# Router and time-step products of a batch in four column groups of 256 tokens, expert counts from bfloat16 tables

## The chip, the cores and the metric

The kernel runs on one core of one Trainium2 chip. The metric is the device time of one execution in microseconds (us), the median of a few runs. The engines are named as in the profile: PE is the matrix engine (TensorE), PEld its weight loads, DVE is VectorE, ACT is ScalarE, POOL is GpSimd, SP issues most of the DMAs.

## The reference

Four sequences of 1024 tokens with 256 channels pass through four residual layers, each on the layer norm of what came before it:

```python
x = L0_attn_a_query
x = x + _L0_attn_a_ref(_layernorm(x), ...)   # 16 heads of 16 channels over 1024 tokens
x = x + _L0_ffn_ref(_layernorm(x), ...)      # mixture of 8 experts, one per token, and a shared expert
x = x + _L0_attn_b_ref(_layernorm(x), ...)   # Mamba-2 block: projection, convolution, chunked scan, gate
x = x + _L0_ffn_ref(_layernorm(x), ...)      # the same mixture again
```

Two small products matter here. The router of a mixture multiplies each token's 256 channels by a 256 x 8 matrix; the token goes to the expert with the largest of its 8 values:

```python
logits = x @ router_w
expert_idx = jnp.argmax(logits, axis=-1)
score = jax.nn.sigmoid(jnp.max(logits, axis=-1))
...
dt = zxbcdt[..., D_INNER + CONV_DIM:]        # the last 4 columns of u @ W_in.T: a time step per head
dt = jax.nn.softplus(dt + dt_bias)
```

## The kernel before, in words

Each engine has its own program, written out by hand in the order in which the engine works; semaphores tie them together. There is no scheduler, so the order on an engine is the order of the code. Tokens are held as 32 tiles of 128 (8 tiles to a batch, 4 batches). `XNT` holds the normalized input turned round, channels on the partitions (two halves, `kt`) and tokens along the free dimension.

Attention takes about the first 888 us. Then come, each a function with the same name on several engines:

- **The output projection with the first mixture's norm and router.** PE multiplies one tile of attention output (L1250, L1258), DVE adds it to `X` and takes the norm's statistics, PE turns the normalized tiles round (L1093), ACT copies them to `XNT` (L827). When a batch of 8 tiles is in `XNT`, `rows_transposed` (L1275) multiplies the router's matrix by it: the weights are padded to 32 columns, so the result is 32 rows of 1024 tokens. They are put in two column groups of the array, 512 tokens in each, both in bank 6 of PSUM. ACT copies them to `LGT` (L899). `rows_back` (L1285) turns `LGT` back with four matmuls against a few columns of the identity, so that tokens lie on the partitions, in bank 7.
- **The mixture.** DVE reads the logits into `L` (L1763) and makes one-hot tables of the chosen expert (`OH`, L1773). PE multiplies `OH` by a triangle of ones (`tri_lt`, L1349) and by ones (L1350), which gives each token its place within its tile and each tile's counts. DVE works out every token's row (L1778 to L1849). Meanwhile PE computes the shared expert (`gate_up` L1294 and L1299, `down` L1340), then POOL gathers tokens by expert (L714), PE computes 39 expert tiles (L1388, L1398) and POOL scatters the results (L719). DVE adds them (L1899).
- **The Mamba block.** While DVE still adds the last batches, PE computes `rows_transposed` of each batch with `wdt`, the columns of the time steps (`normalized`), and `rows_back`; DVE makes the time steps from them (`time_steps`, L1978). Then per batch come convolution, gate and `mix_batch`, a loop over 8 chunks between PE, ACT, DVE and POOL. From the second batch on, `mix_batch` also holds `rows_transposed` and `rows_back` of the batch before, for the second mixture's router; the last batch's stand after the loop (at about 1586 us).
- **The second mixture**, as the first.

In all, `rows_transposed`, the copy to `LGT` and `rows_back` run twelve times: 4 for the first router, 4 for the time steps, 4 for the second router. The counts run twice. A float32 matmul of this code appears in the trace as two records.

Of the kernel before, what the change touches and what calls it, by code (L numbers as in the profile page):

```python
# [16 lines left out]
ALU = mybir.AluOpType  # L17
# [7 lines left out]
P = 128  # L25
# [24 lines left out]
PAD = 3  # L50
# [134 lines left out]
def build(nc, x, w_qk, w_v, w_proj, b_proj, w_router, w_gu, w_down, ws_gate, ws_up, ws_down,  # L185
          w_conv_in, w_z, w_dt, w_taps, b_taps, dt_bias, a_log, d_skip, norm_w, w_out, out):
    ctx = ExitStack()
    with ctx:
        def sb(name, shape, dt=F32, stack=ctx):
            return stack.enter_context(nc.sbuf_tensor(name, shape, dt))  # L190
# [24 lines left out]
        tri_le = sb("tri_le", [P, P])  # L215
        tri_lt = sb("tri_lt", [P, P])
        tri_gt = sb("tri_gt", [P, P])
# [47 lines left out]
        XN = sb("XN", [P, LN_SLOTS, D])  # L265
        LGT = sb("LGT", [2 * FEW, 512])
        L = sb("L", [P, NT, NE])
# [19 lines left out]
        BEST = sb("BEST", [P, NT], stack=moe)  # L287
        OH = sb("OH", [P, NT, NE], stack=moe)
        TE = sb("TE", [P, NE, NT], stack=moe)
# [10 lines left out]
        EIDC = sb("EIDC", [P, MT], stack=moe)  # L300
        EID = sb("EID", [P, MT], I32, stack=moe)
        SCORE = sb("SCORE", [P, NT], stack=moe)
        SRS = sb("SRS", [P, NT], stack=moe)
# [9 lines left out]
        TIT = sb("TIT", [P, NT, 2, MT], BF16, stack=moe)  # L313
        PTILE = sb("PTILE", [P, NT], stack=moe)
        PROW = sb("PROW", [P, NT], stack=moe)
        IDXF = sb("IDXF", [P, MT], stack=moe)
        IDX = sb("IDX", [P, MT], I32, stack=moe)
        OWN = sb("OWN", [P, MT], stack=moe)
        IDY = sb("IDY", [P, MT], I32, stack=moe)
# [244 lines left out]
        def _(pool):  # L564
# [54 lines left out]
            def split(n, half, use):  # L619

                cols = slice(half * HALF, half * HALF + HALF)
                pool.wait_ge(misc_free, use + 1)
                pool.tensor_tensor(HML[:, 1, cols], R[:, :], zeros[:, :], ALU.add).then_inc(mid_done, 1)  # L623
                pool.wait_ge(mid_done, n * 2 + half + 1)
                pool.tensor_tensor(HML[:, 2, cols], R[:, :], HML[:, 1, cols], ALU.subtract).then_inc(split_done, 1)
# [22 lines left out]
            split(1, 0, 6)  # L648
            split(1, 1, 7)
            pool.memset(ones[:, :], 1.0).then_inc(tri_ready, 1)  # L650
            pool.wait_ge(tri_ready, 1)
            for tri, op, sign in ((tri_le, ALU.is_ge, 1), (tri_lt, ALU.is_gt, 1), (tri_gt, ALU.is_gt, -1)):
                pool.affine_select(out=tri[:, :], in_=ones[:, :], compare_op=op, fill=0.0, base=0,
                                   pattern=[[sign, P]], channel_multiplier=-sign).then_inc(tri_ready, 1)
            pool.wait_ge(tri_ready, 4)

# [152 lines left out]
        def _(act):  # L809
# [85 lines left out]
            def rows_transposed_out(use, b):  # L895
                act.wait_ge(rowsT_ready, transposed_before(use, b) + 1)
                if use * NB + b > 0:
                    act.wait_ge(rows_ready, use * NB + b)
                act.activation(LGT[:, :], ps[0:2 * FEW, 6, :], ACT.Copy).then_inc(rowsT_out, 1)  # L899

# [181 lines left out]
        def _(pe):  # L1082
# [182 lines left out]
            def columns(b, g):  # L1265

                return ds(b * XCOLS + (PAD + g * 512), 512)

            def rows_transposed(use, weight, b):

                if transposed_before(use, b) > 0:
                    pe.wait_ge(rowsT_out, transposed_before(use, b))
                for kt in range(KT):
                    for s in range(2):
                        mm = pe.matmul(ps[s * FEW:(s + 1) * FEW, 6, :], weight[:, kt, :], XNT[:, kt, columns(b, s)],  # L1275
                                       start=(kt == 0), stop=(kt == KT - 1))
                mm.then_inc(rowsT_ready, 1)

            def rows_back(rows, place):

                pick = ident[0:2 * FEW, 0:2 * FEW].rearrange("p (s c) -> p s c", s=2)[:, :, 0:rows]
                at = place * TB * rows
                to = ps[:, 7, at:at + TB * rows].rearrange("p (s r c) -> p s r c", s=2, r=4)
                for r in range(4):
                    mm = pe.matmul(to[:, :, r, :], LGT[:, r * P:(r + 1) * P], pick, start=True, stop=True)  # L1285
                mm.then_inc(rows_ready, 1)
# [23 lines left out]
            def mixture(n):  # L1310
# [34 lines left out]

                pe.wait_ge(tri_ready, 4)
                pe.wait_ge(route, n * ROUTE_STEPS + 5)
                flat = OH[:, :, :].rearrange("p t e -> p (t e)")
                pe.matmul(ps[:, 6, 0:NT * NE], tri_lt[:, :], flat, start=True, stop=True)  # L1349
                pe.matmul(ps[:, 6, NT * NE:2 * NT * NE], ones[:, :], flat, start=True, stop=True).then_inc(count_ready, 1)  # L1350

# [223 lines left out]
        def _(dve):  # L1575
# [128 lines left out]

            dve.wait_ge(tri_ready, 1)
            dve.tensor_tensor_scan(COUNT[:, :], ones[:, :], zeros[:, 0:P], 0.0, ALU.add, ALU.add).then_inc(table_step, 1)
            dve.memset(ENDS[:, 0:1], 0.0).then_inc(table_step, 1)
            dve.wait_ge(tri_ready, 4)
            dve.tensor_reduce(PINDEX[:, :], tri_gt[:, :], AX.X, ALU.add).then_inc(table_step, 1)
# [498 lines left out]
```

## Time and profile before

| what | value |
|---|---|
| median of 3 runs | 1790.37 us (1787.8 to 1790.6) |
| the profiled execution | 1797.4 us, its span 1795.7 us |
| mean granted TensorE clock in it | 0.978 of full |
| PE busy | 1705.5 us, 95% of the span, 8930 matmul records |
| DVE busy | 1245.9 us, 69% |
| ACT busy | 939.2 us, 52% |
| POOL busy | 547.5 us, 30% |
| chain that ended last, by engine | PE 77%, POOL 7%, issue 6%, DVE 5%, ACT 2%, DMA 1% |

The profiled execution took 1797.4 us, of which 1.7 us lie outside the span; it is 7 us (0.4%) above the median of the runs. A row of the chain gives the stretch that a piece of work holds of the path that ended last; a row of the timeline gives start, duration, engine, line, operation and, in brackets, how long the engine was idle before it and what released it. In the trace's time the attention ends near 888, the first mixture's early part runs from 956 to 1012, its experts to 1130, the Mamba block to 1576, the second mixture to the end.

### The profile page before, as it was taken

How to read it: one execution, taken by the hardware profiler on the slowest of the kernel's cores; microseconds unless marked ns; L12 is line 12 of the kernel's file. 1: busy time of each engine (PE TensorE's matmuls, PEld its weight loads, DVE VectorE, ACT ScalarE, POOL GpSimd, SP SyncE). 2: the span in 40 equal slices, each digit the busy share in tenths (PEclk: the TensorE clock that was granted, in tenths of full speed). 3: DMA queues.
4: the chain of work that ended last, by engine and by line, in shares of the span. 5: the costliest groups of instructions: out<-in, count | busy, mean ns of one | idle time of the engine just before them, and what ended most of it. 6: DMA issues, size and time to landing. Idle time of an engine off the chain costs nothing.

```text
span 1795.7 us, 27223 instructions
## 1 busy us (share of the span) xinstructions
PE 1705.5 (95%) x8930; PEld 870.5 (48%) x8931; DVE 1245.9 (69%) x2382; ACT 939.2 (52%) x1871; POOL 547.5 (30%) x743
## 2 busy tenths in 40 slices
PE   6999999999999999999998999988999999989998
PEld 3233243333423333322364799544646474646995
DVE  5888888888798878888265434666675867764334
ACT  1377767777677766777732233245363637323331
POOL 3123112321113112100414376112525160634761
PEclk8799999999999999999999999898999999999999
DMA  2222213102222110220412222400000000043226
GB/s 97 54 33 37 36 36 60 29 15 30 60 37 36 37 30 8 36 37 2 158 60 92 76 92 88 132 18 1 1 7 1 6 1 24 1 165 105 91 88 203
DMA packets 68367, 95.14 MB, mean 53 GB/s; under 512 B 11514, under 2 KB 53371, under 8 KB 67996
## 3 DMA queue, kind: packets, MB, share of 16 engines
q1 hardware_dynamic: 58994, 71.85, 16.2%
q0 software_dynamic: 7488, 20.46, 3.7%
q8 instruction: 68, 1.11, 0.3%
q10 hardware_dynamic: 1770, 1.33, 0.2%
q14 instruction: 47, 0.39, 0.1%
HBM read 44.13 MB, written 22.81 MB: 37 GB/s over the span
## 4 chain that ended last, share of the span: by engine, by line
PE 77%; POOL 7%; issue 6%; DVE 5%; ACT 2%; DMA 1%; SPq 1%; DVEq 0%; POOLq 0%; ACTq 0%
PE ps L1160 14%; PE ps L1133 14%; PE ps L1148 12%; PE ps L1388 4%; PE ps L1480 3%; PE ps L1113 3%; PE ps L1470 3%; PE ps L1340 3%; PE ps L1294 3%; PE ps L1299 2%; POOL experts_y L719 2%; PE ps L1398 2%; POOL XR L714 2%; POOL G L764 1%; PE ps L1258 1%
## 5 line engine op out<-in xcount | busy, mean ns | idle before, releaser
L1648 DVE TENSOR_REDUCE MX<-ps 128x1 f32<-128x512 f32 x1024 | 644.8, 684 | 62.2 <-PE ps L1133 54.8
L873 ACT ACTIVATE PB<-ps 128x512 f32<-128x512 f32 x1024 | 543.7, 599 | 221.9 <-PE ps L1148 221.1
L1133 PE MATMUL ps<-KS,QS 96*128 96x512 bf16 x1024 | 400.1, 392 | 5.5 <-DVE MX L1648 3.2
L1148 PE MATMUL ps<-QS,KS 99*128 99x512 bf16 x1024 | 346.7, 380 | 2.3 <-ACT PB L873 2.3
L1160 PE MATMUL ps<-PB,VQ 128*32 128x512 f32 x2048 | 273.5, 605 | 0.1
L1133 PEld LDWEIGHTS ps<-KS,QS 96*128 96x128 bf16 x1024 | 99.2, 97 | 309.0 <-DVE MX L1648 240.4
L1148 PEld LDWEIGHTS ps<-QS,KS 99*128 99x128 bf16 x1024 | 99.6, 98 | 125.3 <-ACT PB L873 56.2
L1388 PE MATMUL ps<-XRT,WT 128*128 128x128 f32 x1248 | 153.7, 277 | 3.2 <-DVE WT L1888 3.2
L1388 PEld LDWEIGHTS ps<-XRT,WT 128*128 128x128 f32 x1248 | 147.1, 193 | 3.7 <-issue 2.1
L714 POOL DMA_INDIRECT XR<-experts_x,IDX x78 | 80.1, 1027 | 84.7 <-PE ps L1379 66.9
L1894 DVE TENSOR_TENSOR HT<-ps,SGR 128x256 f32<-128x256 f32 x78 | 33.1, 425 | 96.6 <-ACT SGR L953 96.6
L719 POOL DMA_INDIRECT experts_y<-YS,IDY x78 | 79.8, 1023 | 35.3 <-issue 20.0
L1160 PEld LDWEIGHTS ps<-PB,VQ 128*32 128x32 f32 x2048 | 40.4, 108 | 102.8 <-ACT PB L873 86.9
L1936 DVE SCALAR_TENSOR_TENSOR XC<-XPRE,taps,XC 128x1024 f32<-128x1024 f32 x60 | 76.0, 1284 | 15.8 <-ACT XC L984 14.3
L623 POOL TENSOR_TENSOR HML<-R,zeros 128x512 bf16<-128x512 f32 x30 | 38.3, 1275 | 159.5 <-DVE R L1626 159.5
L953 ACT ACTIVATE SGR<-ps 128x256 f32<-128x256 f32 x78 | 30.0, 384 | 107.3 <-PE ps L1388 107.3
L1888 DVE COPY WT<-ARENA 128x1024 f32 x78 | 54.7, 702 | 41.6 <-issue 41.4
L638 POOL TENSOR_TENSOR NMP<-NM,zeros 128x16 bf16<-128x16 f32 x32 | 7.1, 222 | 245.0 <-DVE NM L1654 245.0
L1021 ACT ACTIVATE XN<-G 128x512 f32<-128x512 f32 x32 | 20.2, 632 | 116.4 <-POOL G L764 116.4
L1398 PE MATMUL ps<-WD,HT 128*128 x312 | 80.5, 380 | 0.3 <-DVE HT L1894 0.3
L631 POOL TENSOR_TENSOR VQ<-VS,zeros 128x512 f32<-128x512 f32 x16 | 20.3, 1268 | 183.2 <-PE ps L1160 97.4
L1480 PE MATMUL ps<-XNT,wci 128*128 128x512 f32 x160 | 71.0, 596 | 4.0 <-ACT XPRE L979 4.0
(249 smaller groups left out, 2509.2 us busy)
## 6 DMA issues: line engine op xcount, KB each, us to landing
QS<-HML SPq DMA_DIRECT2D x192, 64.0 KB, 2.7
KS<-HML SPq DMA_DIRECT2D x90, 128.0 KB, 4.6
ARENA<-in_w_gu SPq DMA_DIRECT2D x16, 512.0 KB, 6.8
experts_x<-XS SPq DMA_DIRECT2D x16, 512.0 KB, 2.9
XS<-experts_y SPq DMA_DIRECT2D x16, 512.0 KB, 5.1
XIN<-in_x SPq DMA_DIRECT2D x16, 256.0 KB, 3.9
X<-in_x SPq DMA_DIRECT2D x4, 1024.0 KB, 10.0
WD<-in_w_down SPq DMA_DIRECT2D x2, 2048.0 KB, 9.0
```

The source lines that it names most:

```text
L714: pool.indirect_dma_start(XR[:, t % 4, :], None, xs_dram, bass.IndirectOffsetOnAxis(IDX[:, t:t + 1], 0)).then_inc(xr_in[t % 4], 16)
L719: pool.indirect_dma_start(ys_dram, bass.IndirectOffsetOnAxis(IDY[:, y:y + 1], 0), YS[:, y % Y_SLOTS, :], None).then_inc(y_stored[y % Y_SLO ...
L873: act.activation(PB[:, ks % 2, m, :], ps[:, (step * QH + m) % SCORE_BANKS, :], ACT.Exp, scale=float(HD) ** -0.5).then_inc(exp_done, 1)
L1133: pe.matmul(ps[:, ROW_BANK + unit % ROW_BANKS, :], QS[0:ROWS, q % STACKS, half, m, qt * P:(qt + 1) * P], KS[0:ROWS, q % STACKS, m, kh * HA ...
L1148: pe.matmul(ps[:, n % SCORE_BANKS, :], KS[0:SROWS, slot, m, kt * P:(kt + 1) * P], QS[0:SROWS, slot, half, m, :], start=True, stop=True).th ...
L1160: mm = pe.matmul(ps[32 * m:32 * m + 32, 6, :], VQ[:, j % 2, kt, m, :], PB[:, ks % 2, m, :], start=(kt == 0), stop=(kt == TB - 1))
L1388: mm = pe.matmul(ps[:, 2 + v, m * P:(m + 1) * P], WT[:, v, kt, m * P:(m + 1) * P], XRT[:, v, kt, :], start=(kt == 0), stop=(kt == KT - 1))
L1398: mm = pe.matmul(ps[:, 6 + v, 0:D], HT[:, v, ft, :], WD[:, ds(e, 1), ft, :].rearrange("p a f -> p (a f)"), start=(ft == 0), stop=(ft == FT ...
L1480: mm = pe.matmul(ps[:, k % 2, :], wci[:, kt, CT_ORDER[ct], :], XNT[:, kt, ds(b * XCOLS + (PAD + half * 512), 512)], start=(kt == 0), stop= ...
L1648: dve.tensor_reduce(MX[:, g % 2, n:n + 1], ps[:, ROW_BANK + unit % ROW_BANKS, :], AX.X, ALU.max).then_inc(max_taken, 1)
L1888: dve.tensor_copy(WT[:, u % 2, :, :].rearrange("p k f -> p (k f)"), WGU[:, ds(e, 1), :, :].rearrange("p a k f -> p (a k f)")).then_inc(wt_ ...
L1936: dve.scalar_tensor_tensor(XC[:, tile, :], XPRE[:, ct % 2, k:k + S], taps[:, tile, k:k + 1], XC[:, tile, :], ALU.mult, ALU.add).then_inc(t ...
```

## The change

`rows_transposed` now uses four column groups with 256 tokens in each, so that the result takes all 128 partitions and 256 columns of bank 6 instead of 64 partitions and 512 columns. A call has eight float32 matmuls of 256 columns instead of four of 512. ACT copies 128 x 256 elements instead of 64 x 512. `rows_back` needs two matmuls over 128 partitions instead of four over 64. `OH`, the triangle `tri_lt` and a new table of ones, `ones_bf`, are bfloat16, so that the counts are two bfloat16 matmuls. POOL sets one more table at the start. A few small tables change place in memory.

```diff
-        tri_lt = sb("tri_lt", [P, P])
+        tri_lt = sb("tri_lt", [P, P], BF16)
+        ones_bf = sb("ones_bf", [P, P], BF16)
...
-        LGT = sb("LGT", [2 * FEW, 512])
+        LGT = sb("LGT", [P, S // 4])
...
-        OH = sb("OH", [P, NT, NE], stack=moe)
+        OH = sb("OH", [P, NT, NE], BF16, stack=moe)
...
+            pool.memset(ones_bf[:, :], 1.0).then_inc(tri_ready, 1)
             pool.memset(ones[:, :], 1.0).then_inc(tri_ready, 1)
...
-                act.activation(LGT[:, :], ps[0:2 * FEW, 6, :], ACT.Copy).then_inc(rowsT_out, 1)
+                act.activation(LGT[:, :], ps[:, 6, 0:S // 4], ACT.Copy).then_inc(rowsT_out, 1)
...
                 for kt in range(KT):
-                    for s in range(2):
-                        mm = pe.matmul(ps[s * FEW:(s + 1) * FEW, 6, :], weight[:, kt, :], XNT[:, kt, columns(b, s)],
+                    for s in range(4):
+                        mm = pe.matmul(ps[s * FEW:(s + 1) * FEW, 6, 0:S // 4], weight[:, kt, :],
+                                       XNT[:, kt, b * XCOLS + PAD + s * S // 4:b * XCOLS + PAD + (s + 1) * S // 4],
                                        start=(kt == 0), stop=(kt == KT - 1))
...
-                pick = ident[0:2 * FEW, 0:2 * FEW].rearrange("p (s c) -> p s c", s=2)[:, :, 0:rows]
+                pick = ident[:, :].rearrange("p (s c) -> p s c", s=4)[:, :, 0:rows]
                 at = place * TB * rows
-                to = ps[:, 7, at:at + TB * rows].rearrange("p (s r c) -> p s r c", s=2, r=4)
-                for r in range(4):
+                to = ps[:, 7, at:at + TB * rows].rearrange("p (s r c) -> p s r c", s=4, r=2)
+                for r in range(2):
                     mm = pe.matmul(to[:, :, r, :], LGT[:, r * P:(r + 1) * P], pick, start=True, stop=True)
...
-                pe.matmul(ps[:, 6, NT * NE:2 * NT * NE], ones[:, :], flat, start=True, stop=True).then_inc(count_ready, 1)
+                pe.matmul(ps[:, 6, NT * NE:2 * NT * NE], ones_bf[:, :], flat, start=True, stop=True).then_inc(count_ready, 1)
```

On PE, at the end of the output projection and the start of the first mixture, the program before reads as follows (a row is a line, an operation, its output and inputs, and the output's partitions and columns; `x4` are four in a row as the code issues them):

```order
L1093 MATMUL ps<-ident,XN 128x128 x4
L1275 MATMUL ps<-XNT,wrouter 32x512 x4
L1093 MATMUL ps<-ident,XN 128x128 x4
L1285 MATMUL ps<-ident,LGT 128x2x8 x4
L1294 MATMUL ps<-XNT,wsg 128x512 x2
L1299 MATMUL ps<-XNT,wsu 128x512 x2
L1093 MATMUL ps<-ident,XN 128x128 x12
L1275 MATMUL ps<-XNT,wrouter 32x512 x4
L1285 MATMUL ps<-ident,LGT 128x2x8 x4
```

The same place of PE's program after the change, where the lines have moved by two or three:

```order
L1095 MATMUL ps<-ident,XN 128x128 x4
L1277 MATMUL ps<-XNT,wrouter 32x256 x8
L1095 MATMUL ps<-ident,XN 128x128 x4
L1288 MATMUL ps<-ident,LGT 128x4x8 x2
L1297 MATMUL ps<-XNT,wsg 128x512 x2
L1302 MATMUL ps<-XNT,wsu 128x512 x2
L1095 MATMUL ps<-ident,XN 128x128 x12
L1277 MATMUL ps<-XNT,wrouter 32x256 x8
L1288 MATMUL ps<-ident,LGT 128x4x8 x2
```

Nothing has moved past anything: the order of the rows is the same, and two of them have other shapes and counts. The program of PE has 3071 rows before and after.

On ACT, at the same place, the copy to `LGT` stands between the same two neighbours before and after:

```order
L827 ACTIVATE XNT<-ps 128x2x256
L899 ACTIVATE LGT<-ps 64x512
L827 ACTIVATE XNT<-ps 128x2x256
L906 ACTIVATE SG<-ps 128x512
L827 ACTIVATE XNT<-ps 128x2x256 x3
L899 ACTIVATE LGT<-ps 64x512
L926 ACT_TABLE_LOAD
```

The same of ACT after the change:

```order
L829 ACTIVATE XNT<-ps 128x2x256
L901 ACTIVATE LGT<-ps 128x256
L829 ACTIVATE XNT<-ps 128x2x256
L908 ACTIVATE SG<-ps 128x512
L829 ACTIVATE XNT<-ps 128x2x256 x3
L901 ACTIVATE LGT<-ps 128x256
L928 ACT_TABLE_LOAD
```

Only the shape of the copy differs. The programs of DVE and of SP have the same rows, and POOL's has one more (the new `memset`).

## Rows read from the trace of the kernel before

**Rows 1.** Chain that ended last, 912 to 991: start us, us, engine, output, line.

```profile
912.64 1.84 PE ps L1275 x8
914.48 0.37 PE ps L1250 x2
...
917.24 0.99 PE ps L1285 x8
...
920.98 0.22 PE ps L1250 x2
...
942.71 1.94 PE ps L1275 x8
944.67 0.60 ACT LGT L899
945.31 1.06 PE ps L1285 x8
...
960.38 0.43 PE ps L1350 x2
...
990.45 0.46 PE ps L1363 x8
```

**Rows 2.** Groups of instructions by line and shape: busy us, mean ns of one.

```profile
L1275 PE MATMUL ps<-XNT,wrouter 128*32 128x512 f32 x64 | 15.3, 598 | 2.0 <-ACT XNT L827 1.5 <-ACT XNT L1000 0.5
```

**Rows 3.** Timeline of PE in attention: start us, us, engine, line, operation.

```profile
500.82 0.60 PE L1148 MATMUL ps<-QS,KS 99*128 99x512 bf16 x2
...
502.04 1.06 PE L1160 MATMUL ps<-PB,VQ 128*32 128x512 f32 x8
503.04 0.39 PE L1133 MATMUL ps<-KS,QS 96*128 96x512 bf16 x1
```

**Rows 4.** Timeline of ACT in the output projection.

```profile
907.69 0.38 ACT L892 ACTIVATE cT<-ps 128x256 f32<-128x256 f32 x1 [0.37 <-PE ps L1250]
```

**Rows 5.** Timeline of DVE in the first mixture's routing.

```profile
964.34 0.69 DVE L1725 TENSOR_TENSOR HS<-ps,SG 128x512 f32<-128x512 f32 x1 [0.81 <-PE ps L1299]
```

**Rows 6.** Timeline from the first mixture's end to the time steps, 1152 to 1211.

```profile
1152.70 3.63 PE L1275 MATMUL ps<-XNT,wdt 128*32 128x512 f32 x8 [0.75 <-ACT XNT L827]
...
1164.22 0.69 DVE L1725 TENSOR_TENSOR HS<-ps,SG 128x512 f32<-128x512 f32 x1 [1.22 <-issue]
...
1176.56 1.38 DVE L1590 TENSOR_SCALAR XN<-X,MV,RS 128x256 f32<-128x256 f32 x4 [2.99 <-PE ps L1093]
...
1188.54 2.96 DVE L1590 TENSOR_SCALAR XN<-X,MV,RS 128x256 f32<-128x256 f32 x8
...
1190.72 1.28 PE L1093 MATMUL ps<-ident,XN 128*128 128x128 f32 x8 [0.33 <-DVE XN L1590]
...
1203.45 1.39 DVE L1590 TENSOR_SCALAR XN<-X,MV,RS 128x256 f32<-128x256 f32 x4 [4.99 <-PE ps L1093]
...
1210.67 0.29 DVE L1978 TENSOR_TENSOR RA<-ps,dtb 128x128 f32<-128x128 f32 x1 [2.00 <-PE ps L1285]
```

**Rows 7.** Busy time per stretch: PE, PEld, DVE, ACT, POOL, then granted clock (PEclk).

```profile
1147.60:1157.80 10.20, 9.00 (x26) 4.36 (x27) 9.50 (x34) 2.98 (x5) 0.00 (x0) 0.50 0.16 54
...
1342.00:1350.00 8.00, 6.81 (x51) 5.17 (x51) 5.58 (x15) 2.89 (x8) 5.65 (x9) 1.00 0.01 2
1436.00:1444.00 8.00, 6.76 (x38) 5.14 (x39) 4.25 (x11) 1.37 (x4) 5.03 (x7) 0.79 0.00 0
```

**Rows 8.** Timeline in the mix loop of the second batch, and one row of the third.

```profile
1338.53 1.16 PE L1433 MATMUL ps<-XRW,MTM 128*128 128x128 f32 x8 [1.00 <-DVE MTM L2047]
...
1345.60 0.69 DVE L2055 TENSOR_TENSOR T<-ps,SM 128x512 f32<-128x512 f32 x1 [0.53 <-PE ps L1442]
...
1347.09 1.27 POOL L764 TENSOR_TENSOR G<-Y,ARENA 128x512 f32<-128x512 f32 x1 [0.27 <-DVE Y L2060]
...
1441.16 0.69 DVE L2055 TENSOR_TENSOR T<-ps,SM 128x512 f32<-128x512 f32 x1 [2.04 <-PE ps L1442]
```

**Rows 9.** Chain that ended last, the second mixture's last router batch.

```profile
1586.52 1.94 PE ps L1275 x8
```

More of the change, by code:

```diff
@@ L301, in build @@
         EID = sb("EID", [P, MT], I32, stack=moe)
+        PTILE = sb("PTILE", [P, NT], stack=moe)
+        PROW = sb("PROW", [P, NT], stack=moe)
+        IDXF = sb("IDXF", [P, MT], stack=moe)
+        OWN = sb("OWN", [P, MT], stack=moe)
         SCORE = sb("SCORE", [P, NT], stack=moe)
@@ L313, in build @@
         TIT = sb("TIT", [P, NT, 2, MT], BF16, stack=moe)
-        PTILE = sb("PTILE", [P, NT], stack=moe)
-        PROW = sb("PROW", [P, NT], stack=moe)
-        IDXF = sb("IDXF", [P, MT], stack=moe)
         IDX = sb("IDX", [P, MT], I32, stack=moe)
-        OWN = sb("OWN", [P, MT], stack=moe)
         IDY = sb("IDY", [P, MT], I32, stack=moe)
@@ L649, in _ @@
             split(1, 1, 7)
+            pool.memset(ones_bf[:, :], 1.0).then_inc(tri_ready, 1)
             pool.memset(ones[:, :], 1.0).then_inc(tri_ready, 1)
-            pool.wait_ge(tri_ready, 1)
-            for tri, op, sign in ((tri_le, ALU.is_ge, 1), (tri_lt, ALU.is_gt, 1), (tri_gt, ALU.is_gt, -1)):
-                pool.affine_select(out=tri[:, :], in_=ones[:, :], compare_op=op, fill=0.0, base=0,
+            pool.wait_ge(tri_ready, 2)
+            for tri, full, op, sign in ((tri_le, ones, ALU.is_ge, 1), (tri_lt, ones_bf, ALU.is_gt, 1), (tri_gt, ones, ALU.is_gt, -1)):
+                pool.affine_select(out=tri[:, :], in_=full[:, :], compare_op=op, fill=0.0, base=0,
                                    pattern=[[sign, P]], channel_multiplier=-sign).then_inc(tri_ready, 1)
-            pool.wait_ge(tri_ready, 4)
+            pool.wait_ge(tri_ready, 5)
             def normalize_ahead(b, k):
@@ L1344, in mixture @@
                 gate_up(n, 1, 0)
-                pe.wait_ge(tri_ready, 4)
+                pe.wait_ge(tri_ready, 5)
                 pe.wait_ge(route, n * ROUTE_STEPS + 5)
@@ L1702, in _ @@
                             normalize_context(q - 1 if ks == 1 else q, arg)
-            dve.wait_ge(tri_ready, 1)
+            dve.wait_ge(tri_ready, 2)
             dve.tensor_tensor_scan(COUNT[:, :], ones[:, :], zeros[:, 0:P], 0.0, ALU.add, ALU.add).then_inc(table_step, 1)
             dve.memset(ENDS[:, 0:1], 0.0).then_inc(table_step, 1)
-            dve.wait_ge(tri_ready, 4)
+            dve.wait_ge(tri_ready, 5)
             dve.tensor_reduce(PINDEX[:, :], tri_gt[:, :], AX.X, ALU.add).then_inc(table_step, 1)
```

## The prediction

> **What bounds the kernel now.** I read the chain that ended last first, because a saving is worth something only where the changed instructions stand on it. It is a chain of PE for three quarters of the span, so the question for each of the twelve calls is whether PE waits for something else soon after. In the output projection the chain goes straight through the changed work: a router product holds 1.84 us of it, the turning back 0.99 us [rows 1]. In the third and fourth batch the copy to `LGT` is on it too, between the two: 1.94, 0.60 and 1.06 us in a row [rows 1]. Each of the two count matmuls holds 0.43 us [rows 1]. Then I read the timeline of each place where a call stands, for the idle time of the engines behind it. That tells how much of a saving each wait can take before another engine ends last [rows 5, 6, 8].
>
> **The products.** A router product is eight records of about 598 ns [rows 2], and yet all eight hold only 1.84 us: two column groups run side by side. What four groups cost is in attention, where L1160 does the same with four: float32, 32 columns of weights in each group, four different inputs of 512 columns, one bank. Its eight records take 1.00 us from their start to the next matmul (502.04 to 503.04) [rows 3]. So eight records go in two rounds of four there and in four rounds of two here. The difference of 0.84 us is two rounds, 0.42 us a round, and 1.00 - 0.84 = 0.16 us is fixed. The changed product has sixteen records of half the length: four rounds of four, 0.21 us each, so 0.84 + 0.16 = 1.00 us. It saves **0.84 us**.
>
> The bounds: nothing, if half-length records no longer overlap four at a time; and on the other side two more groups cannot do better than halve the 1.84, 0.92 us. A pace of issue could bind before the array does, since sixteen loads and sixteen matmuls must leave in 0.84 us. The nearest row is L1363, eight pairs in 0.46 us, 57 ns a pair [rows 1]; sixteen would take 0.92 us, which with 0.16 fixed makes 1.08 and saves 0.76. I take 0.84, as L1160 is the nearest in kind, and keep 0 and 0.92.
>
> A page speaks against halving the columns: the Trainium skill, "TensorE: Matmul & The Clock Gate", section "Wait — 56ns, not 53.3ns?", says that with hardware decode off each matmul costs some 62 ns of its sequencer, whatever its length. By that (an estimate) sixteen records would need 0.99 us and the product 1.15, a saving of 0.69. The 57 ns of the row above hold a weight load as well, so this trace does not show that cost.
>
> **The turning back.** 0.99 us for eight records of 128 weight columns; half of them 0.50 us. The transposes behind it hold 0.37 us after a change of the array's shape and 0.22 us in steady running [rows 1]. The rows stand over 64 partitions now and over 128 afterwards, as their neighbours do, so I count the 0.15 as saved too: **0.65 us**. Where the copy is awaited, half of 1.06 and 0.15: 0.68 us. Lower bound 0.50 (the shape costs remain); upper 0.65 + 0.15, were there a cost in front of it as well.
>
> **The copy.** 0.60 us for 512 columns [rows 1]; a copy of 128 x 256 takes 0.38 [rows 4]. **0.21 us** where PE waits for it, nothing elsewhere.
>
> **The counts.** Two float32 matmuls of 256 columns, 0.86 us. In attention the second of two bfloat16 matmuls of 512 columns ends 0.22 us after the first (0.60 for both, 0.38 for one) [rows 3]; 256 columns are 0.11 and two are 0.22. It saves **0.64 us** in each mixture. Behind it, DVE's chain waits 0.81 us for the following gate at 964.34 [rows 5], so 0.64 passes through. DVE writes and reads `OH` in bfloat16 in two operations a mixture. Nothing in the trace has this shape. They have 256 columns; a product of 512 takes 0.69 us [rows 5], 256 some 0.35 (an estimate), and should the narrow type double or halve that, the four move by 1.4 us at most in all. I take nothing.
>
> **Where it counts.** *Output projection and routing, first mixture:* all is on PE's chain. Two batches at 0.84 + 0.65 = 1.49, two at 0.84 + 0.21 + 0.68 = 1.73, the counts 0.64: 7.1 us. After that PE, DVE and POOL follow each other through the experts, each released by the one before, so the whole shift goes on to 1148.
>
> *Time steps, four calls.* The first product takes 3.63 us, as the clock was granted at half (0.50) in that stretch, from 1147.6 to 1157.8 [rows 6, 7]. Its saving is twice as long there, but the gate behind it then runs more of its time at half; I count 0.84. DVE waits 1.22 us for that gate [rows 6], so it passes. The turning back of batch 0 (0.65) passes as DVE waits 2.99 us for the transposes behind it [rows 6]. Batch 1 is lost: DVE works from 1176.56 on the taps and the experts' rows, and when it comes to normalize batch 2 at 1188.54 it has waited for nobody, and PE already waits 0.33 us for it at 1190.72 [rows 6]. Those 1.49 us become PE's wait. Batch 2 passes: DVE waits 4.99 us for PE behind it, more than 1.49. Batch 3 passes: with its copy 1.73, less than the 2.00 that DVE waits [rows 6]. Sum 0.84 + 0.65 + 1.49 + 1.73 = 4.7 us.
>
> *The router inside the mix loop, three calls.* The product is hidden: PE waits 1.00 us for DVE right after it [rows 8]. The turning back is not: DVE waits 0.53 us for PE two steps on, but POOL's gate product behind that waits only 0.27 us [rows 8]; from there POOL's own work sets the loop. 3 x 0.27 = 0.8 us.
>
> *The last router batch and its counts:* the same chain as in the fourth batch [rows 9], 1.73 + 0.64 = 2.4 us.
>
> Sum 7.1 + 4.7 + 0.8 + 2.4 = **15.0 us**. The profiled execution would go from 1797.4 to 1782.4 us. The median of the runs lies 7.0 us below that execution; I take the saving from it: 1790.4 - 15.0 = **1775.4 us**. The new table of POOL is set once, early in attention, which PE and DVE pace; I cost it at nothing, and without that cover at less than the 1.27 us that POOL takes for four times the columns [rows 8].
>
> **The rivals.**
>
> *The products do not get shorter (1782).* If four short groups do not run side by side, the eight products that count (4 + 3 + 1) lose 0.84 each: 15.0 - 6.7 = 8.3 us saved, 1782.1. L1160 speaks against it; that its records are twice as long speaks a little for it. 0.10.
>
> *The savings stop where they first meet another engine (1781).* Only the first mixture's part and the last batch's get through, 7.1 + 2.4 = 9.5 us, 1780.9. For it: in the Mamba block the engines take turns every few microseconds, and DVE's waits there are small. Against it: three of the four waits of the time steps are longer than what is taken from them. 0.12.
>
> *More is saved (1771).* In the third batch's mix loop DVE waits 2.04 us where it waits 0.53 in the second [rows 8]; there the clock fell (0.79 in that stretch against 1.00) [rows 7]. The fourth batch looks like the third. Should these two falls go away with the shifted phase, 2 x 1.5 us are saved, and with batch 1 of the time steps (1.5) the time would be 1770.9. 0.08.
>
> *Slower: the clock falls more often.* The change takes work from PE between waits and leaves the waits, and two of them grow (0.33 us at 1190.72 becomes 1.8, 1.00 us at 1338.53 becomes 1.8). A stretch of PE-paced work at half clock takes twice its time: the product at 1152.70 takes 3.63 instead of 1.84 [rows 1, 6]. The gain of 15.0 us is gone when 15 us of PE's work that now runs at full clock runs at half; the place would be the end of the output projection from 937 on and the time steps, where the small waits are. At 20 us of such work the time is 1795. Against it: around the waits of 1.00 and 0.53 us in the second batch's mix loop the clock stayed at full (1.00) [rows 7, 8], and elsewhere waits shrink. The page named above, section "HAM oscillation — how this bites in real kernels", holds that bursts of matmuls with waits between them lose the clock again and again. 0.04.
>
> *No change.* POOL's scatter and gather and the DMAs behind them could take the first mixture's 7.1 us back, if they were bound by something that does not shift; with the time steps lost as well, under 3.6 us would be left. I see no such thing: the gathers wait for DVE's tables. 0.04.
>
> **How the numbers follow.** My forecast has 0.62. Its own range is 1773 to 1778, from the turning back (some ten calls, 0.15 each, 1.5 us), DVE's narrow type (1.4 us) and the runs' scatter of 1.4 us. The range that leaves out 0.18 takes in the second and third rival: **1771 to 1782**. Measurements of this kernel tell a change from none beyond about 0.2%, 3.6 us. Faster by more: 0.62 + 0.10 + 0.12 + 0.08 = 0.92; same 0.04; slower 0.04.
>
> **What would show it.** The sixteen records of a product start in bunches of four, and it holds about 1.00 us; two rows of turning back hold 0.5 us and the transposes behind them 0.22; each count 0.11 us. PE's wait before 1190 grows to about 1.8 us, and DVE's waits of 1.22, 4.99 and 2.00 us shrink by 0.8, 1.5 and 1.7. The product in the mix loop is shorter and PE's wait behind it longer. I am wrong if products hold 1.8 us still, if the granted clock shows more stretches at half, or if the expert part of the first mixture starts less than 6 us sooner.

## The result, and the profile after

The changed kernel takes **1777.15 us**, the median of 4 runs (1773.55 to 1778.35), against 1790.48 us (4 runs, 1787.8 to 1792.92) of the kernel before, measured beside it. The ratio is 0.992, its 95% interval 0.9904 to 0.9937: 13.3 us less in the medians, where 15.0 was forecast, and 1.75 us above the forecast of 1775.4. Two further comparisons of the same two kernels gave 0.9929 (0.9916 to 0.9943) and 0.9917 (0.9896 to 0.9939).

The profiled execution of after took 1773.55 us (span 1771.8, granted clock 0.985 in the mean). That of before took 1797.4 at 0.978. This pair lies 24 us apart, almost twice what the medians do. The rest goes with the clock: between 900 and 1760 us that execution of before has 41 us at half clock and the one of after 17; with the kernel before run again, the profiled execution has 14 and took 1788.19 us at 0.986. What follows therefore compares pieces and waits, not the two ends.

The chain that ended last, of after, where [rows 1] and [rows 9] stand for before (start us, us, engine, output, line; a product is now L1277, the turning back L1288, the copy L901, the counts L1352 and L1353, the transposes behind them L1252 or L1095):

```profile
912.61 1.00 PE ps L1277 x16
913.62 0.37 PE ps L1252 x2
...
914.85 0.59 PE ps L1095 x4
...
916.52 0.36 PE ps L1288 x4
916.89 0.25 PE ps L1252 x2
...
939.82 1.07 PE ps L1277 x16
940.89 0.59 PE ps L1095 x4
941.48 0.55 PE ps L1288 x4
...
948.19 1.12 PE ps L1277 x16
...
949.33 0.39 ACT LGT L901
...
949.77 0.63 PE ps L1288 x4
...
953.91 0.11 PE ps L1352
954.02 0.11 PE ps L1353
...
1565.10 1.11 PE ps L1277 x16
```

The product holds 1.00 us instead of 1.84, and 1.07 to 1.12 instead of 1.94 where ACT is awaited ahead of it. The turning back holds 0.36 instead of 0.99 and the transposes behind it 0.25; the copy 0.39 instead of 0.60; a count 0.11 instead of 0.43.

The group that answers to [rows 2] (out<-in, partitions x columns; busy us, mean ns of one):

```profile
L1277 PE MATMUL ps<-XNT,wrouter 128*32 128x256 f32 x128 | 8.6, 385 | 2.0 <-ACT XNT L829 1.5 <-ACT XNT L1002 0.5
```

Sixteen records of 385 ns fit into 1.00 us, so they still run side by side. In the first call they start in four bunches of four, at 912.54, 912.78, 913.00 and 913.22, as forecast.

The timeline of after where [rows 6] and [rows 8] stand for before (start us, us, engine, line, operation, and in brackets the idle time before it and its releaser):

```profile
1141.73 1.07 PE L1277 MATMUL ps<-XNT,wdt 128*32 128x256 f32 x16 [0.75 <-ACT XNT L829]
...
1163.82 1.38 DVE L1593 TENSOR_SCALAR XN<-X,MV,RS 128x256 f32<-128x256 f32 x4 [2.26 <-PE ps L1095]
1165.42 1.11 PE L1095 MATMUL ps<-ident,XN 128*128 128x128 f32 x8 [1.27 <-ACT XNT L829]
1175.79 2.82 DVE L1593 TENSOR_SCALAR XN<-X,MV,RS 128x256 f32<-128x256 f32 x8
1176.23 1.40 PE L1095 MATMUL ps<-ident,XN 128*128 128x128 f32 x8 [0.37 <-DVE XN L1593]
1177.83 1.28 PE L1095 MATMUL ps<-ident,XN 128*128 128x128 f32 x8 [0.20 <-DVE XN L1593]
1188.99 1.38 DVE L1593 TENSOR_SCALAR XN<-X,MV,RS 128x256 f32<-128x256 f32 x4 [3.42 <-PE ps L1095]
1194.75 0.29 DVE L1981 TENSOR_TENSOR RA<-ps,dtb 128x128 f32<-128x128 f32 x1 [0.54 <-PE ps L1288]
...
1318.55 1.07 PE L1277 MATMUL ps<-XNT,wrouter 128*32 128x256 f32 x16
1321.47 1.16 PE L1436 MATMUL ps<-XRW,MTM 128*128 128x128 f32 x8 [1.84 <-DVE MTM L2050]
1327.93 0.68 DVE L2058 TENSOR_TENSOR T<-ps,SM 128x512 f32<-128x512 f32 x1
1329.72 1.26 POOL L766 TENSOR_TENSOR G<-Y,ARENA 128x512 f32<-128x512 f32 x1
```

Read DVE's starts against those of [rows 6]. DVE normalizes a batch in two halves. The second half of batch 1, which waits for the turning back of batch 0, moved from 1176.56 to 1163.82, by 12.74 us; the first half of batch 2 from 1188.54 to 1175.79, by 12.75. So between them, where batch 1's product and turning back stand, nothing was gained. The second half of batch 3 moved from 1203.45 to 1188.99, by 14.46: 1.71 more, from batch 2's calls. The time steps (now L1981) moved from 1210.67 to 1194.75, by 15.92: 1.46 more, from batch 3's. DVE's waits ahead of the second halves and of the time steps fell from 2.99, 4.99 and 2.00 to 2.26, 3.42 and 0.54. The first product, which ran at half clock before (3.63 us), holds 1.07 here. In the mix loop PE's wait behind the product went from 1.00 to 1.84, the length that the product lost, and the waits of DVE (0.53) and POOL (0.27) are gone [rows 8].

### The profile page after: what moved, and what is told of

Read it like the earlier page. It is cut to its first block, busy times and chain, and to the rows that moved or that the text cites. A ratio compares the mean times of both kernels' runs of the same rounds, so it can differ in the third digit from the quotient of the medians.

```text
span 1771.8 us, 27312 instructions
## 1 busy us (share of the span) xinstructions
PE 1676.4 (95%) x8974; PEld 856.9 (48%) x8975; DVE 1245.3 (70%) x2382; ACT 936.2 (53%) x1871; POOL 548.4 (31%) x744
## 4 chain that ended last, share of the span: by engine, by line
PE 75%; POOL 8%; issue 6%; DVE 6%; ACT 2%; DMA 1%; SPq 1%; DVEq 0%; POOLq 0%; ACTq 0%
PE ps L1162 14%; PE ps L1135 14%; PE ps L1150 13%; PE ps L1391 4%; PE ps L1483 3%; PE ps L1115 3%; PE ps L1343 3%; PE ps L1473 3%; PE ps L1297 2%; PE ps L1302 2%; POOL experts_y L721 2%; PE ps L1401 2%; POOL G L766 2%; POOL XR L716 2%; PE ps L1260 1%
```

## The experiments

Two theories were to be told apart. **The forecast's:** the gain is the sum of the work that left a path that PE sets, and a saving in front of another engine is worth nothing. **Its rivals:** the products themselves give nothing or give it elsewhere; the counts or the copy make the gain; or what is lost against the forecast goes to the clock. All runs, in order (the first four were measured beside the same runs of the kernel before, and so were the next four and the next three):

| kernel | median us (runs) | ratio to before, 95% interval |
|---|---|---|
| before_again | 1791.15 (12) | 1.0007 (0.9994 to 1.0019) |
| after_again | 1778.45 (6) | 0.9929 (0.9916 to 0.9943) |
| counts_alone | 1792.18 (12) | 1.0005 (0.9992 to 1.0018) |
| float_counts | 1779.89 (6) | 0.9937 (0.9922 to 0.9951) |
| more_where_hidden | 1775.65 (5) | 0.9915 (0.9900 to 0.9929) |
| more_where_paced | 1783.99 (6) | 0.9953 (0.9934 to 0.9972) |
| group_by_group | 1778.15 (4) | 0.9922 (0.9903 to 0.9941) |
| back_twice | 1782.63 (6) | 0.9952 (0.9939 to 0.9965) |
| after_third | 1777.57 (6) | 0.9917 (0.9896 to 0.9939) |
| mix_filled | 1775.90 (6) | 0.9914 (0.9892 to 0.9935) |
| waits_filled | 1773.12 (5) | 0.9888 (0.9865 to 0.9911) |
| more_filled | 1771.60 (5) | 0.9889 (0.9869 to 0.9910) |

**Both kernels again** (before_again, after_again; no edit).

> The kernel before, unchanged, for a second profile. My account: the profiled execution before and the one after lie 23.9 us apart, and the sum of the changed instructions is only 15; the other 9 us are stretches of half clock (6.8 us from 976.9, 3.4 from 1014.5, parts of those at 1243, 1437 and 1533), which come and go from one execution to the next. Then a second profile has a ratio of 1.00, its span differs from 1795.7 by up to 8 us, and its half-clock stretches lie elsewhere. Rival: the change itself removes those stretches, because PE arrives at other waits; then the same stretches near 977, 1014, 1437 and 1533 appear in this profile too, with the same lengths.

> The changed kernel, unchanged, for a second profile. My account: ratio 0.992 (0.990 to 0.994), that is 13 to 16 us, and the stretches at half clock after 70 us are again not all in the places of its first profile. Rival (the change keeps the clock up): the same five stretches as in its first profile (1137, 1216, 1229, 1509, 1588) and a ratio of 0.987 or less.

The medians of the kernel before against itself differ by less than 0.1%. Its executions spread from 1788 to 1798 us, with the granted clock from 0.986 down to 0.978; the profiled one of before, at 1797.4, was near the upper end. The half-clock stretches near 977 and 1014 are not in before_again's profile, while group_by_group, a changed kernel, has them (from 970 and 1008): they come and go, and the rival that the change removed them is refuted. One near 1437 is there again, from 1432.

**The counts alone.** The router's part is put back to two column groups; only the bfloat16 tables stay.

```diff
-        LGT = sb("LGT", [P, S // 4])
+        LGT = sb("LGT", [2 * FEW, 512])
...
-                    for s in range(4):
-                        mm = pe.matmul(ps[s * FEW:(s + 1) * FEW, 6, 0:S // 4], weight[:, kt, :],
...
+                    for s in range(2):
+                        mm = pe.matmul(ps[s * FEW:(s + 1) * FEW, 6, :], weight[:, kt, :], XNT[:, kt, columns(b, s)],
```

> The kernel before with only the bfloat16 tables for the counts. My account: the two count matmuls hold 0.22 us of PE instead of 0.86 in each mixture, all of it on the path, so 1.3 us, ratio 0.9993, within what is no change in the times; in the trace two rows of 0.11 us, and DVE's wait at the following gate 0.6 us shorter. Rival: the narrow table slows DVE's two operations on it, so that the row of OH takes more than 0.42 us or the product with OH more than 0.62, and the time does not fall or rises by up to 1.4 us.

Its chain, the first count and the second:

```profile
959.15 0.11 PE ps L1351
959.26 0.11 PE ps L1352
```

The work is shorter by the 0.64 us that was forecast, but the time shows no difference that can be told from none: the forecast 1.3 us (0.9993) lies inside the interval. The narrow table does not slow DVE: its row of `OH` takes 0.42 us and the product with `OH` 0.63, as before. Its wait at the following gate is 0.43 us shorter (0.38 for 0.81), not the expected 0.6.

**Everything but the counts.**

```diff
-        tri_lt = sb("tri_lt", [P, P], BF16)
-        ones_bf = sb("ones_bf", [P, P], BF16)
+        tri_lt = sb("tri_lt", [P, P])
+        ones_bf = sb("ones_bf", [P, P])
...
-        OH = sb("OH", [P, NT, NE], BF16, stack=moe)
+        OH = sb("OH", [P, NT, NE], stack=moe)
```

> The changed kernel with float32 tables for the counts: the four column groups and the turning back alone. My account: it loses 1.3 us against the changed kernel, ratio to the kernel before 0.9927 where the changed kernel has 0.992; the two count matmuls hold 0.86 us again. Rival (most of the gain comes from the counts, which release the routing): ratio above 0.996.

Its chain at the counts:

```profile
954.08 0.43 PE ps L1352 x2
954.51 0.43 PE ps L1353 x2
```

The median lies 1.44 us above that of after_again, measured beside it, the direction and size that two times 0.64 would give, though the intervals overlap. The gain of 13 us is the router's part, not the counts'.

**More products where they are hidden.** The product is made three times, with the same values, in batch 1 of the time steps and in the three calls of the mix loop.

```diff
-                for kt in range(KT):
+                for kt in list(range(KT)) * (3 if (use, b) == (1, 1) or (use == 2 and b < NB - 1) else 1):
```

> The changed kernel with the product made three times over (the same result) in four calls that I hold to be hidden: batch 1 of the time steps and the three inside the mix loop. My account: two more products of 0.84 us fit into PE's wait of 1.8 us in each, so the time stays (ratio to the kernel before 0.993, to 0.3%). Rival one (they are on the path): 4 x 1.7 = 6.7 us slower than the changed kernel, ratio 0.9967. Rival two (a longer wait of PE in the mix loop lets the clock fall, as at 1323 and 1419 in the second profile of the changed kernel): with the wait filled these stretches at half clock go, and the time falls by 1.5 to 3 us, ratio 0.9915.

Eight products more cost nothing in the time: 1775.65, below the 1778.15 of group_by_group beside it. The places that the forecast called lost or hidden are so: one batch of the mix loop, from DVE's reading of its logits (L2110) to that of the next, takes 93.42 us here with three products and 93.42 in after with one, where no half-clock stretch lies in it. That the time is rather lower, and what that has to do with the clock, is taken up with mix_filled.

**More products where PE sets the pace.** Made twice in seven other calls: the four of the first router, batches 2 and 3 of the time steps, and the last router batch.

```diff
-                for kt in range(KT):
+                for kt in list(range(KT)) * (2 if use == 0 or (use, b) in ((1, 2), (1, 3), (2, 3)) else 1):
```

> The changed kernel with the product made twice (the same result) in seven calls that I hold to be on the path: four of the first router, batches 2 and 3 of the time steps, the last of the second router. My account: each adds four rounds, 0.84 us, 5.9 us in all; ratio to the kernel before 0.9962 where the changed kernel has 0.9929. Rival (other engines take up part of it): under 3 us, ratio 0.9945 or less.

```profile
912.32 1.87 PE ps L1277 x32
```

The row above, of its chain, is the first call: 0.87 us more than in after, for a product of 0.84 without the fixed part. Seven times 0.84 make 5.9 us; the median lies 5.8 above that of group_by_group, which stands in for after here (the two intervals just overlap). In these seven calls a product's time is the kernel's time. The first time-step product (batch 0) is not among them.

**The order inside a product.** All of one column group first, then the next.

```diff
-                for kt in range(KT):
-                    for s in range(4):
+                for s in range(4):
+                    for kt in range(KT):
```

> The changed kernel with the two loops of the product exchanged, so that a column group's two halves of the channels come one after the other before the next group begins. My account is open between two theories of what makes four groups run side by side. If each column group has its own order and PE issues ahead, four records still start together, a product holds 1.00 us and the ratio stays at 0.993. If records start in the order of issue, a group's four records are a chain and only the ends of neighbouring groups overlap: about thirteen steps of 0.21 us, a product of 2.9 us, 8 x 1.9 = 15 us slower, ratio 1.001.

```profile
912.77 1.02 PE ps L1277 x16
```

1.02 us against 1.00, and the ratio of the changed kernel (0.9922): the four groups do not need to alternate in the program to run side by side.

**The turning back made twice.** The second time writes the same values over the first.

```diff
-                for r in range(2):
+                for r in (0, 1, 0, 1):
```

> The changed kernel with the two matmuls of the turning back made twice (the same result). My account: four records more, each bound by its 128 columns of weights, 0.11 to 0.12 us, 0.46 in a call; it counts in the four calls of the first router, in batches 0, 2 and 3 of the time steps and in the last call in full, and with up to 0.27 in each of the three in the mix loop: 8 x 0.46 + 0.8 = 4.5 us, ratio to the kernel before 0.9954. Rival (the turning back is mostly covered, and the gain is all the products'): under 1.5 us, ratio 0.9937 or less.

```profile
914.97 0.81 PE ps L1288 x8
```

Eight records hold 0.81 us where four hold 0.36, 0.45 more. The median is 4.5 us above group_by_group's, as forecast, though the two intervals overlap a little. In the mix loop two batches with one fall of the clock in them take 188.10 us against 187.42 in after_again, 0.34 a batch: the turning back passes there too, in the main.

**The mix loop's wait filled.** First the changed kernel once more. Then the product made three times in the mix loop's three calls alone.

```diff
-                for kt in range(KT):
+                for kt in list(range(KT)) * (3 if use == 2 and b < NB - 1 else 1):
```

> The changed kernel once more, as the measure for the next two. Both theories: about 0.993 of the kernel before (0.9929 was measured with an interval of 0.9916 to 0.9943), and in its profile stretches at half clock in the mix loop of the second and third batch, near 1323 and 1419 us.

> The changed kernel with the router product made three times (the same values) in the three calls inside the mix loop, nowhere else. Theory, that the shorter product leaves PE a longer wait there and that the clock falls behind it: the stretches at half clock near 1323 and 1419 us go, each some 1.5 us, the rest stays: about 3 us less than the changed kernel, 0.9912 of the kernel before. Rival, that what was gained when more products were put into hidden places came from the time steps' call or from chance: the same as the changed kernel, 0.993, or a little above it, with the stretches still there in the profile.

The place in after_third, the timeline of PE:

```profile
1320.52 1.07 PE L1277 MATMUL ps<-XNT,wrouter 128*32 128x256 f32 x16
1323.44 1.81 PE L1436 MATMUL ps<-XRW,MTM 128*128 128x128 f32 x8 [1.84 <-DVE MTM L2050]
```

The stretches around the second and the third batch's call in after_third (length, busy time of PE, PEld, DVE, ACT and POOL, then the granted clock):

```profile
1318.00:1330.00 12.00, 9.43 (x68) 6.64 (x66) 8.76 (x18) 3.24 (x10) 4.62 (x4) 0.86 0.01 1
1414.00:1426.00 12.00, 9.99 (x70) 6.70 (x70) 10.56 (x23) 2.62 (x9) 6.79 (x9) 0.86 0.00 0
```

The same timeline in mix_filled:

```profile
1318.26 2.80 PE L1277 MATMUL ps<-XNT,wrouter 128*32 128x256 f32 x48
1321.17 1.16 PE L1436 MATMUL ps<-XRW,MTM 128*128 128x128 f32 x8
```

And its stretches:

```profile
1318.00:1330.00 12.00, 10.18 (x102) 6.58 (x102) 10.61 (x24) 2.52 (x7) 7.10 (x10) 1.00 0.01 1
1414.00:1426.00 12.00, 10.18 (x83) 6.75 (x71) 10.00 (x26) 3.53 (x10) 6.19 (x11) 1.00 0.01 1
```

In after_third PE waits 1.84 us and then runs in part at half, 1.2 instead of 2.4 GHz (1.81 us for the eight records of L1436 that take 1.16 at full); with the wait filled it does not. Of the seven profiles with the short product and the wait open, six show this fall in the second and third batch (the first profile of after does not: there PE waits as long, and the clock stays at full). Of the four with the wait filled (more_where_hidden, this one and the two below), none does. So the wait makes the fall likely, not certain. That the filling keeps the clock up is not shown either, as the profiles differ ahead of the mix loop too. At the first batch's decays, from about 1214 to 1243 us, all six with the fall have two stretches of 6.8 us at half clock; the first profile of after has two of 3.4, and so have mix_filled and more_where_hidden. The other two differ there, but they fill more waits. The gain in time stays inside the scatter: 1.7 us in the medians, 0.9914 against 0.9917.

**More of PE's waits filled.** As mix_filled, and ahead of three more waits PE multiplies 128x512 values that nobody reads.

```diff
+            def fill(count):
+                for _ in range(count):
+                    pe.matmul(ps[:, 7, :], wsg[:, 0, 0:P], XNT[:, 0, columns(0, 0)], start=True, stop=True)
...
+                    if t == 2:
+                        fill(3)
                     down(t - 1)
...
+                fill(1)
                 for t, u in steps(pe, TILES, 2, 8):
...
+                        pe.wait_ge(y_out, TILES + 2)
+                        fill(3)
                         normalized(0)
```

> As the kernel with the mix loop filled, and float32 matmuls of 128x512 whose result nothing reads in three more of PE's waits: three ahead of the down products of tile 1 in each mixture, one ahead of the expert loop, three ahead of the normalization of batch 0 for the time steps. Theory, that PE's waits of 2.5 to 3 us for DVE make the clock fall behind them: the stretches at half clock near 975, 1010 and 1140 us go, 2 to 5 us less than with the mix loop alone filled, about 0.989. Rival, that the waits don't set the clock there or that the filling (some 0.86 us a matmul, 2.6 us for three) ends up on the path: no stretch goes, or 2 to 6 us more than with the mix loop alone filled, 0.993 to 0.995.

1773.12 us, its slowest run (1773.98) below the fastest of after_third (1774.38): the theory's 0.989, and faster than both kernels. In after_third the clock had fallen over the first time-step product; here the stretch around it is at full. First after_third:

```profile
1120.00:1160.00 40.00, 35.91 (x123) 20.92 (x123) 30.19 (x93) 7.25 (x12) 6.81 (x10) 0.87 0.38 127
```

Then waits_filled, the same stretch and the next:

```profile
1120.00:1160.00 40.00, 36.36 (x134) 20.87 (x133) 30.62 (x95) 7.85 (x13) 7.27 (x11) 1.00 0.41 132
1160.00:1200.00 40.00, 34.05 (x158) 17.58 (x157) 30.44 (x73) 24.42 (x36) 2.42 (x4) 0.91 0.04 8
```

The last row shows the other side: a fall appeared later in the time steps, in a stretch that was at full in after_third. Near 975 and 1010 the expectation could not be put to the test, since after_third had no fall there.

**Two more waits,** at the decays of the first batch and ahead of its first outputs. The fillers take the identity as weights here.

```diff
+                    if t == 0:
+                        fill(3)
                     pe.wait_ge(mtm_done, (t + 1) * SH)
...
                     pe.wait_ge(ra_ready, t + 1)
+                    if t == 2:
+                        fill(4)
                     pe.wait_ge(em_out, t + 1)
```

> As the kernel with the waits filled (the fillers take the identity as weights here), and two more of PE's waits filled, both in the first batch of the Mamba block: four float32 matmuls of 128x512 ahead of the third decay (PE waits 4.46 us there) and three ahead of the first chunk's outputs (2.74 us). Theory, that these waits make the clock fall behind them: the stretches at half clock near 1217 and 1227 us go or shrink, the decays, which take 7.28 us for twelve records, and the eight records of outputs, which take 2.07, come back by 1 to 2 us each: 2 to 3.5 us less than the kernel with the waits filled, about 0.987 of the kernel before. Rival, that the clock there is set by something else, or that the loop between PE, ACT and DVE takes the gain: 0.9888 again, or above it where the fillers end later than the wait.

The timeline of PE in waits_filled, the decays and the outputs:

```profile
1216.15 7.28 PE L1502 MATMUL ps<-RA,tri_gt 128*128 128x512 f32 x12 [4.46 <-ACT ARENA L997]
...
1228.33 2.07 PE L1446 MATMUL ps<-XRW,MTM 128*128 128x128 f32 x8 [2.74 <-DVE MTM L2060]
```

The same timeline in more_filled:

```profile
1217.42 5.80 PE L1506 MATMUL ps<-RA,tri_gt 128*128 128x512 f32 x12 [0.74 <-ACT ARENA L997]
...
1228.13 1.16 PE L1448 MATMUL ps<-XRW,MTM 128*128 128x128 f32 x8 [0.17 <-DVE MTM L2064]
```

The falls there are gone as the theory has it, 1.5 and 0.9 us of these rows; all thirteen other profiles, whose wait of 4.46 us is open, have a fall that begins in it or right behind it. But falls stand at 1154 and 1168 here, where waits_filled had none. The time is 1771.60, the lowest of all, but the ratio 0.9889 is that of waits_filled, against other runs of the kernel before: that this is faster than waits_filled is not shown.

## The prediction's steps: why it was right, and where it was not

**The products: right.** 0.84 us saved in the first call, as worked out from L1160 [rows 3]; more_where_paced shows seven calls that count and more_where_hidden four that don't, as forecast; the eighth that was to count, batch 0 of the time steps, is taken up below. The estimate from the Trainium skill, "TensorE: Matmul & The Clock Gate", section "Wait — 56ns, not 53.3ns?", 1.15 us for a product, is not borne out: it holds 1.00, and 32 records hold 1.87.

**The turning back and the copy: the mechanism right, the sizes too large.** The records of turning back went from 0.99 to 0.36, which is more than half, and the transposes behind from 0.37 to 0.25: 0.75 us in place of 0.65. But the transposes after the product, 0.44 us in steady running, hold 0.59 at 914.85. From the product's start to the end of the transposes behind the turning back it was 5.96 us, 912.64 to 918.60 (the turning back ends at 918.23 [rows 1], and the transposes hold 0.37 there too), and is 4.53, 912.61 to 917.14: 1.43 saved, where 1.49 was forecast. At 914.85 DVE's normalization of the tile has ended only at 914.94, so I take the 0.15 for a wait on DVE; no run tests that. In the third batch, transposes of 0.59 us stand between product and turning back. Before they ran beside the copy of 0.60; now, with the copy at 0.39, they are the longer of the two. From the product to the turning back's end it was 942.71 to 946.37, 3.66 us [rows 1], and is 939.82 to 942.03, 2.21; with 0.12 us by which the gate behind it is shorter (1.80 for 1.92), 1.57 instead of the forecast 1.73. The four calls of the first router make some 6.0 us in place of 6.4. By the end of the routing (L1849 before), counted from the first product, after_again is 6.7 us ahead of before_again (70.55 for 77.24), more than the 6 below which the forecast called itself wrong.

**The counts: right.** 0.43 to 0.11 each. From DVE's reading of the first router's logits to its normalization of batch 0 for the time steps, a stretch at full clock in both profiles, it is 187.38 us in before_again and 186.55 in after_again: 0.8 less, where 0.64 was forecast. In the time of the whole only float_counts suggests it.

**The time steps: batches 1 to 3 right on DVE, batch 0's product wrong, PE's wait wrong.** DVE's starts gained 0.01, 1.71 and 1.46 us over batches 1, 2 and 3, where 0, 1.49 and 1.73 were forecast; batch 0's turning back gave 0.74 for 0.65. Batch 0's product gave nothing where 0.84 was forecast: from DVE's normalization of batch 0 to that of batch 1 it is 22.62 us in before_again and 22.62 in after_again, both at full clock there. PE's wait for DVE behind the gates grew instead, first before_again, then after_again:

```profile
1160.94 3.69 PE L1340 MATMUL ps<-wsd,HS 128*128 128x256 f32 x16 [1.77 <-DVE X L1871]
1154.41 3.69 PE L1343 MATMUL ps<-wsd,HS 128*128 128x256 f32 x16 [2.62 <-DVE X L1874]
```

The 1.22 us that DVE waits for the gate in [rows 6], on which the forecast let this saving pass, came from the half clock of that stretch; in before_again DVE does not wait there. With 10 us at half clock the saving does pass: 24.49 us in before, 23.46 in after_third.

Against before_again, the time from DVE's reading of the first router's logits to the time steps fell from 250.2 to 244.7 us (after_again), 5.5 with the counts in it, where 5.3 was forecast. That agreement is luck. A fall of the clock in each of the two costs 1.6 us in before_again (batch 3 takes 8.83 us for 7.22) and 0.9 in after_again (batch 2 takes 14.10 for 13.20); without them it is 4.8.

PE's wait before the transposes of batch 2 did not grow to 1.8 us as a single wait. Ahead of batch 1's product already, behind the copies to `XNT`, its wait grew from 0.53 for DVE to 1.27 us for ACT at 1165.42; the waits for DVE ahead of batch 2's transposes are 0.37 and 0.20. Who takes batch 1's lost saving was named wrongly; that it is lost was right.

**The mix loop and the last batch: the work right, the clock wrong.** The waits there did what was forecast. But the forecast took it that the clock stays at full behind such a wait, as it did behind 1.00 us [rows 7, 8], though the wait would grow to 1.84. That step failed: the fall came in six of seven profiles, and costs 0.65 us on the row of L1436 and about as much on those behind it. The loop passes on less of it: a batch with a fall takes 93.97 us (the last in after) where one without takes 93.42, so two falls cost about 1 us. Nor are both new: the kernel before has falls as long in its mix loop, at 1437.7 and 1533.2 in its first profile and near 1432 and 1436 in before_again and counts_alone.

More goes at the decays of the first batch, which the change does not touch. PE's wait there is 4.46 us in both kernels, but around and behind it the same six profiles of the changed kernel have their two stretches of 6.8 us at half clock, where before_again and counts_alone have one of 3.4. From the time steps to the first logits read in the mix loop it is 137.0 to 137.4 us in these six, 134.15 in after, 134.2 in before_again and counts_alone. Why the stretches are longer is open.

From the time steps to the second mixture's rows the trace shows how far the clock can go either way: against before_again the first profile of after gained 3.8 us there, where 3.2 was forecast, and after_third, with the two falls and longer ones at the decays and at the last router batch, nothing. This is the forecast's fourth rival in small, and its sign, more stretches at half clock, did come. The clock listed with every execution bears it out: in the mean it is 0.980 over 16 executions of the changed kernel and 0.982 over 64 of the kernel before. At equal clock the changed kernel gains more than the medians say: at 0.981 the median of three executions is 14.7 us below that of fourteen of before, at 0.979 17.5 (four and four), at 0.983 16.3 (two and five). This suggests that the medians of the three comparisons, 13.3, 12.2 and 15.4 us apart where 15.0 was forecast, hold a gain of some 15 us or more and a loss by the clock of about 2. That the forecast came within 3 us each time is then in part luck: the savings that it had too large, and the clock that it left at full, stand against some that gave more than it counted. How much each is worth is not shown.

The Trainium skill, "TensorE: Matmul & The Clock Gate", section "HAM oscillation — how this bites in real kernels", holds that matmuls in bursts with waits between them lose the clock again and again. The trace agrees in direction: falls stand behind PE's waits of 1.84, 2.74 and 4.46 us, and those behind the last two are gone where these are filled.

**The rivals.** Products not shorter: refuted by the chain. Savings stop at other engines: true of batch 0's product and of batch 1 in the time steps, refuted for the rest by DVE's starts. More saved: a fall in the third batch stayed in six of seven profiles. No change: refuted.

## What to carry to other kernels

Price a column-group product by its rounds, not by its instructions: sixteen short records in four groups cost what four of them cost in a row and 0.16 us. Ask of each shortened step which engine gets there next, and of what ran beside it, whether it is now the longer. Before a saving is passed on by a wait of another engine, look whether that wait stands in a stretch at half clock: at full clock it may be gone. Where a saving only lengthens PE's wait, it is not free: look at the granted clock behind that wait, and try filling it with work that nobody reads. Compare executions at the same granted clock before a missing microsecond is explained by the work.

## What the runs showed of the hardware

- Column groups keep an order of their own: listed group by group, sixteen records take 1.02 us, listed in turns 1.00. Had they run in the program's order alone, the sixteen at some 0.21 us each would have held over 3 us (an estimate).
- The short product made twice costs 0.87 us for the second; so 0.13 of the first is fixed, where 0.16 was forecast.
- Work whose result nobody reads made the kernel faster (waits_filled against after_third): 1773.12 against 1777.57 us, with PE's granted clock at 0.984 against 0.979 in the profiled pair.
- With waits filled a fall can stand elsewhere: at full from 1120 to 1160, then 0.91 from 1160 to 1200, where the kernel without fillers had it the other way round. That the filling moved it is not shown: after_again, without fillers, has a fall from 1166 too.
- The clock alone spreads the executions of one kernel: five of the kernel before at 0.978 have a median of 1797.2 us, eight at 0.986 one of 1788.3.
